# Two of three split-precision energy products stacked over 128 contraction rows

### What is the reference?

```
q = einsum('nchw,oc->nohw', x, wq) + bq      # 64 channels; k alike
v = einsum('nchw,oc->nohw', x, wv) + bv      # 512 channels
e_row = einsum('ncyx,ncyi->niyx', q, k)
e_col = einsum('ncyx,ncix->niyx', q, k)      # diagonal set to -1e30
attn = softmax(concat([e_row, e_col], axis=1), axis=1)
out = einsum('niyx,ncyi->ncyx', a_row, v) + einsum('niyx,ncix->ncyx', a_col, v)
x = gamma * out + x
# then per group of 16 channels: covariance over all pixels, shrink, Cholesky,
# and the inverse factor applied to the centred x
```

### What was edited?

High keys are copied into both halves of `k_hi`. Once these two copies have landed, the low queries are copied over the high keys in partitions 64 to 127 of `qk_hi`. One product over 128 rows, (q_hi, q_lo) x (k_hi, k_hi), then takes the place of two products over 64. Each piece has four moves of 192 KB where it had two, the last of them behind a wait of ScalarE's queue for the first two (`highs_moved`), and in the first four pieces the high moves are issued at another place.

```diff
+        highs_moved = [sem(f"highs_moved{i}") for i in range(QP)]
...
-                def move(i, part, moved):
-                    act.dma_start(moved[0:D, i * PX:(i + 1) * PX], part[D:2 * D, i * PX:(i + 1) * PX]).then_inc(keys_moved[i], 16)
+                def piece(part, half, i):
+                    return part[half * D:(half + 1) * D, i * PX:(i + 1) * PX]
 
                 def move_high(i, o=0):
                     act.wait_ge(qk_high, n * (QP + NG) + (QP + 2 * i + 2 if o else i + 1))
-                    move(i, qk_hi, k_hi)
+                    for half in range(2):
+                        act.dma_start(piece(k_hi, half, i), piece(qk_hi, 1, i)).then_inc(highs_moved[i], 16)
 
                 def move_low(i, o=0):
                     act.wait_ge(qk_low, n * (QP + NG) + (QP + 2 * i + 2 if o else i + 1))
-                    move(i, qk_lo, k_lo)
+                    act.dma_start(piece(k_lo, 0, i), piece(qk_lo, 1, i)).then_inc(keys_moved[i], 16)
+                    act.wait_ge(highs_moved[i], n * 64 + (o * 32 + 32))
+                    act.dma_start(piece(qk_hi, 1, i), piece(qk_lo, 0, i)).then_inc(keys_moved[i], 16)
...
                 qk_part(0)
+                move_high(0)
                 high_part(1, 0)
                 qk_part(1)
+                move_high(1)
                 high_part(1, 1)
-                move_high(0)
                 move_low(0)
                 values_high(0)
-                move_high(1)
 
                 qk_part(2)
+                move_high(2)
                 move_low(1)
                 high_part(2, 0)
                 store_v(0)
                 qk_part(3)
                 high_part(2, 1)
-                move_high(2)
+                move_high(3)
                 move_low(2)
                 values_high(1)
-                move_high(3)
...
-                        parts = ((qk_lo, k_hi), (qk_hi, k_lo), (qk_hi, k_hi))
-                        for i, (q, k) in enumerate(parts):
-                            last = nc.tensor.matmul(e_lines[e % 2][0:H, r, :], qk_line(q, l), qk_line(k, l), start=i == 0, stop=i == 2)
+                        nc.tensor.matmul(e_lines[e % 2][0:H, r, :], qk_line(qk_hi, l, D), qk_line(k_lo, l, D), start=True, stop=False)
+                        last = nc.tensor.matmul(e_lines[e % 2][0:H, r, :], qk_line(qk_hi, l, 2 * D), qk_line(k_hi, l, 2 * D),
+                                                start=False, stop=True)
```

More of the change, by code:

```diff
@@ L193, in col_piece, with qk_line @@
             return part[:, i * R * H:(i + 1) * R * H].rearrange("p (l j) -> p l j", j=H)
-        def qk_line(part, l):
-            return part[0:D, l * H:(l + 1) * H]
+        def qk_line(part, l, rows):
+            return part[0:rows, l * H:(l + 1) * H]
         att_lines = att[0:H, :, :].rearrange("p o (l i) -> p (o l) i", i=H)
```

### What did one profiled run look like?

One profiled execution on the slowest core, in us unless ns is written; L12 is line 12 of the kernel. 1 busy time (PEld: TensorE's weight loads), 2 busy tenths in 40 slices (PEclk: granted clock), 3 DMA queues, 4 the chain that ended last, 5 costly groups with the idle time before them and its releaser, 6 DMA issues.

```text
span 5073.7 us, 93921 instructions
## 1 busy us (share of the span) xinstructions
PE 4487.3 (88%) x39234; PEld 3548.2 (70%) x39234; DVE 3170.5 (62%) x4351; ACT 2234.1 (44%) x2943; POOL 1340.8 (26%) x1068
## 2 busy tenths in 40 slices
PE   8988999899988998899989998999889988677777
PEld 5777777777777677767777777777776778433333
DVE  6746784678556765677467846785677656533333
ACT  3643365336533454336433653365434544333332
POOL 1640055104620263016400551046202630000000
PEclk9998999999999999999999999999999999899999
DMA  7689858995789668985898589967896789599999
GB/s 243 193 244 361 309 173 264 328 362 177 240 281 358 225 217 250 361 288 184 247 371 315 172 260 313 366 188 242 284 357 227 222 257 358 201 427 428 428 427 405
DMA packets 926419, 1465.39 MB, mean 289 GB/s; under 512 B 42384, under 2 KB 784304, under 8 KB 894256
## 3 DMA queue, kind: packets, MB, share of 16 engines
q1 hardware_dynamic: 713360, 977.99, 57.7%
q10 hardware_dynamic: 212640, 481.40, 25.4%
HBM read 975.81 MB, written 445.68 MB: 280 GB/s over the span
## 4 chain that ended last, share of the span: by engine, by line
PE 55%; DMA 24%; DVE 12%; ACT 3%; issue 2%; POOL 2%; SPq 1%; ACTq 1%; DVEq 0%
PE pair L1033 25%; DMA att<-y_dram 10%; PE bank L1064 9%; PE pair L1123 7%; DMA att<-x 5%; DMA vbuf<-v_dram 4%; DMA xs<-v_dram 3%; PE misc L1088 2%; DVE qk L827 2%; PE bank L1171 2%; DVE att L832 2%; PE bank L1133 2%; PE bank L1049 2%; PE pair L1171 2%; PE misc L1142 2%
## 5 line engine op out<-in xcount | busy, mean ns | idle before, releaser
L480 POOL TENSOR_TENSOR xs<-xt,xs 128x512 fp32r<-128x512 f32 x576 | 859.3, 1493 | 2659.3 <-ACT xs L545 2658.3
L1033 PE MATMUL pair<-wv_hi,xs 128*128 128x512 f32 x4608 | 1497.9, 397 | 54.5 <-POOL xs L480 39.6
L1033 PEld LDWEIGHTS pair<-wv_hi,xs 128*128 128x128 f32 x4608 | 868.7, 189 | 266.0 <-POOL xs L480 38.5
L1033 PE MATMUL pair<-wv_lo,xs 128*128 128x512 f32 x2304 | 901.7, 391 | 0.0
L545 ACT CAST xs<-xt 128x512 fp32r<-128x512 f32 x576 | 377.4, 657 | 883.0 <-PE pair L1033 866.9
L767 DVE SCALAR_TENSOR_TENSOR vbuf<-pair,cst,vbuf 128x512 f16<-128x512 f32 x576 | 404.3, 743 | 278.9 <-ACT vbuf L552 278.8
L692 ACT ACTIVATE ytr<-bank,cst 128x512 f16<-128x512 f32 x384 | 261.7, 686 | 612.9 <-PE misc L1142 317.4
L994 DVE TENSOR_SCALAR att<-pair,cst 128x384 f32<-128x384 f32 x384 | 237.2, 618 | 459.2 <-PE pair L1171 459.2
L827 DVE SCALAR_TENSOR_TENSOR qk<-pair,cst,qk 128x768 f32<-128x768 f32 x384 | 389.0, 1015 | 200.9 <-PE pair L1123 200.0
L1064 PE MATMUL bank<-att,wqk 128*128 128x384 f32 x1536 | 502.8, 487 | 8.0 <-DMA att<-x 8.0
L1033 PEld LDWEIGHTS pair<-wv_lo,xs 128*128 128x128 f32 x2304 | 434.9, 189 | 82.5
(11 more groups left out here) (143 smaller groups left out, 6696.9 us busy)
## 6 DMA issues: line engine op xcount, KB each, us to landing
att<-x SPq DMA_DIRECT2D x192, 768.0 KB, 10.1
xt<-x SPq DMA_DIRECT2D x288, 512.0 KB, 4.4
v_dram<-vbuf ACTq DMA_DIRECT2D x288, 512.0 KB, 4.8
qk<-x SPq DMA_DIRECT2D x192, 768.0 KB, 8.9
out<-att ACTq DMA_DIRECT2D x128, 1152.0 KB, 18.7
y_dram<-qk ACTq DMA_DIRECT2D x180, 768.0 KB, 13.9
att<-y_dram SPq DMA_DIRECT2D x120, 1152.0 KB, 18.0
vbuf<-v_dram SPq DMA_DIRECT2D x208, 512.0 KB, 7.6
```

Source lines behind the costliest of these rows:

```text
L480: pool.tensor_tensor(xs[:, q, 1, :, :], xt[:, t % 2, :, q::SUB], xs[:, q, 0, :, :].bitcast(F32), ALU.subtract).then_inc(xs_lo, 1)
L1033: last = nc.tensor.matmul(pair[:, t % 2, q, :], lhs, rhs, start=i == 0, stop=i == len(terms) - 1)
```

### How long did it take before?

| | |
|---|---|
| median of 3 runs | 5070.77 us (5068.48 to 5072.11) |
| the profiled execution | 5075.44 us, span 5073.7 us |
| mean granted TensorE clock | 0.973 |
| TensorE matmuls busy | 4487.3 us, 88% of the span |
| TensorE weight loads busy | 3548.2 us, 70% (beside the matmuls) |
| VectorE busy | 3170.5 us, 62% |
| ScalarE busy | 2234.1 us, 44% |
| GpSimd busy | 1340.8 us, 26% |
| DMA | 1465.39 MB, mean 289 GB/s |

### What was expected?

TensorE was taken to pace the column half, with the second energy buffer the next limit and VectorE busy in the row half. 5071 - 26 = 5045 us, the 0.5 us per image terms offsetting, shaded to 5048, between 5018 and 5076.

### What happened to the run time?

New time over old: 1.1029, so slower.

The changed kernel takes 5589.51 us (median of four, 5581.06 to 5602.79) where the kernel before takes 5069.62 us in the same comparison: a ratio of 1.1029, interval 1.1015 to 1.1043, 520 us slower.

The account below looks back on a forecast made before the run.

Parts of the forecast that it names:

- 16 products per group at 47 ns each: Energy groups on TensorE: a 128-row matmul costs what a 64-row one does; dropping eight saves 0.37 us a group.
- the moves: First piece: its last move starts after two others landed, at 3.9 us a move; 0.5 us per image lost.
- The rival that was named for a slower kernel: Six middle iterations: ScalarE waits for high moves, 1 us each, 48 us in all, 5093 us; chance of slower 0.14.
- the second energy buffer: Column half: 0.48 us of slack, so every second iteration stalls 0.64 us, leaving 3.2 us per image gained.
- the gain by the end: Whole kernel: 26 us of at most 72 us arrives, from 5071 to 5045 us, shaded to 5048.
- The row half did give its gain back: Row half and four iterations behind: TensorE waits its row gain away behind other engines; 0.5 us per image gained.

### Why was the prediction wrong?

The prediction was 5048 us, between 5018 and 5076, with a chance of 0.14 for slower; the kernel took 5589.51 us, 10.3% more than before.

**The step that failed: 16 products per group at 47 ns each.** The prediction took a 128-row matmul to cost what a 64-row one does, and dropped a third of the energy products' time. That a 128-row product costs the same is true: in a kernel whose energy products all have 128 rows they start 45 to 46 ns apart. What failed is to price them without their neighbours. The change puts a 64-row and a 128-row product in turn, and TensorE then starts one every 172 ns, at full clock and with nothing to wait for. With the same 16 products sorted, eight of 64 rows and then eight of 128, and every move left as in the change, the kernel took 5090.67 us: the order alone is about 500 of the 520 us. That is the main cause.

The traces show that going from one row count to the other costs about 0.12 us (172 against 47 ns): one change among eight products adds 0.12 us, a change at every product adds 0.12 us to every product. The weight loads change with it: one starts every 172 ns and lasts 116 to 119, so none overlaps another, where before 24 loads of 122 ns each took 1.15 us together. By the Trainium skill, "TensorEngine Tiling (Array Packing)", section "Key Properties", changing the tiling mode drains the engine. The trace agrees with that if products over 64 and over 128 rows are two such modes, which no run here shows. Whether the engine empties at each change, or only the next weight load can't run ahead, was not separated.

**A consequence that the prediction did not have: the clock.** While the products alternate, the granted clock goes from 1.00 to 0.50, that is from 2.4 to 1.2 GHz, and is back at 1.00 only later in the next value projection, which takes 7.81 us in place of 5.66. An estimate of the parts: 32 products at 172 ns and an unchanged projection of 5.66 us make an iteration of 11.2 us; it measured 13.9, and 7.95 before. So of the 6.0 us per iteration about 3.2 are the changes of row count at full clock and 2.7 the half clock. Over 96 iterations that would be 570 us; some of it falls where TensorE idled before, in the tiles behind the row half. The share of the clock was worked out from rows and not tried by itself.

**Underestimated: the moves.** The prediction gave the moves 0.5 us per image, by their landing time of 3.9 us. With the change's moves alone, and the three 64-row products of before, the kernel took 5119.77 us, 52 us more by the ratio of 1.0102, or 6.5 us per image. The cost is not in the landing: with four moves per piece at the old places and no wait between them the ratio was still 1.0094, with the new places alone 1.0011. At the start of an image's energies ScalarE issues four moves in line, about 0.6 us each, ahead of a cast that feeds the next projection; in the first image that cast starts 2.60 us after ScalarE's last work, TensorE waits 1.22 us, and the clock of that iteration is 0.85. Whether the issue time alone or also the traffic of the moves holds the work up was not separated. The rival that was named for a slower kernel, ScalarE standing in its queue for the high moves in the six middle iterations, missed: with the moves alone the stretch that holds those iterations was about as long as before (36.7 against 36.5 us in the first image, from the last row energies to the first column energies), and the cost lay in the first two iterations of an image (11.10 and 10.20 us there, 7.95 before).

**Right: the second energy buffer.** The prediction said that in the column half every second iteration would stall, since the subtraction that frees the second buffer ends 8.59 us after its iteration began. With one 64-row product per line left out and nothing else changed, the periods were 7.23, 7.24, 7.95, 7.23 and 7.92 us, with TensorE waiting 0.49 and 0.50 us for that subtraction (0.64 was predicted). The changed kernel itself, at 13.9 us per iteration, never came to that limit.

**Too high: the gain by the end.** The kernel with that product left out took 5052.52 us, a ratio of 0.9975, about 13 us, where the sum had 26. The row half did give its gain back, as predicted, and more: it gained 1.5 us in the first image and the stretch behind took 3.2 us longer, in which TensorE idled 6.29 us in place of 5.35 and ran part of the time at the lower clock (0.91 against 1.00). Over the eight images that stretch was 2.0 us longer on average. That the lower clock follows from the longer idle time was not tried.

So of the change's three effects, two cost time, and the gain is small: about 500 us for alternating row counts, 52 us for the moves, and some 24 us back for the product that fell away (the ratio of 1.0055 with sorted products and all moves, against 1.0102 with the moves alone). The three were measured in different kernels and need not add up in the changed one: there the first two iterations of the first image take 13.93 and 13.86 us, hardly more than the later ones (13.73 to 13.78), so little of the delay by the moves shows there.

### What carries over to other kernels?

Before two small products are stacked into one over more contraction rows, look at what stands beside it on TensorE: the price of a product holds among its like, and one change of row count cost as much here as two and a half products of 47 ns. If row counts must be mixed, sort by them: the same instructions in another order were 500 us apart. And count what feeds a stacked operand: twice the moves in the queue of an engine whose next instruction TensorE needs cost 1% here, though each landed as fast as before (3.7 us with the moves alone, 3.9 before).

### What did the runs show of the hardware that was not expected?

- 64-row and 128-row float16 products of 96 columns in turn start 172 ns apart at full clock (47 ns among 64-row ones, 45 to 46 ns among 128-row ones), though TensorE is shown as busy all the time (48.00 of 48 us).
- Their weight loads are as short as before: 116 ns over 64 rows and 119 over 128 at full clock, 122 in the kernel before. By the Trainium skill, "TensorE: Matmul & The Clock Gate", section "LDWEIGHTS (loading the stationary operand)", the load goes by columns and not by contraction rows. The trace agrees (96 columns in both). So the loads did not get longer, they stopped overlapping.
- The clock fell to half while TensorE was shown busy without a gap, and, with the moves alone, after a wait of 1.22 us, so that a wait cost more than itself: the first two iterations of the first image had 1.9 us of idle TensorE and were 5.4 us longer.
